# Layer 0's attention: statistics and norms of x spread over the first sequences, and the maximum of the scores taken ahead of the low half of the values

## The diff under test

VectorE took the statistics of the first 8 chunks, and of the other 56 chunks in one run ahead of its loop; now it takes those of 16, 16, 16 and 8 chunks at the ends of turns 0, 1, 2 and 3. GpSimd worked out the norms of groups 1 to 7 in turn 1; now it works out those of group g in turn 4g - 2. In every turn VectorE now takes the maximum of the scores of sequence n, and scales it, ahead of the low half of the values of n - 1.

```diff
@@ -459,9 +459,8 @@
                         pool.wait_ge(b_scaled, 2)
                     else:
                         add_bias(n - 1)
-                    if n == 1:
-                        for g in range(1, k.NC // XG):
-                            norms(g)
+                    if n * SC % XG == XG - 2 * SC and n * SC // XG + 1 < k.NC // XG:
+                        norms(n * SC // XG + 1)
                     if due(n, DIVIDED) is not None:
                         w4_divide(due(n, DIVIDED))
                     if due(n, MULTIPLIED) is not None:
@@ -528,18 +527,16 @@
                 dve.wait_ge(g_ready, 1)
                 v.tensor_scalar(gbv[:, :], gbv[:, :], k.gates[:, gate:gate + 1], None, ALU.mult).then_inc(b_scaled, 1)
                 x_low(0)
-                for n in range(XG // SC, NB):
-                    input_statistics(n)
                 for n in range(NB + 1):
-                    if on(n - 1):
-                        dve.wait_ge(vh_ready, n)
-                        v.tensor_tensor(vp[(n - 1) % 2][1][:, :], ps_v[:, :], vp[(n - 1) % 2][0][:, :], ALU.subtract).then_inc(v_ready, 1)
                     if on(n):
                         dve.wait_ge(scored, n + 1)
                         v.tensor_reduce(negmax[:, :], ps_s[:, :].rearrange("p (c t) -> p c t", c=SC), AX.X, ALU.max,
                                         negate=True).then_inc(max_found, 1)
                         dve.wait_ge(max_found, n + 1)
                         v.tensor_scalar(negmax[:, :], negmax[:, :], scale / A_SCALE, None, ALU.mult).then_inc(max_ready, 1)
+                    if on(n - 1):
+                        dve.wait_ge(vh_ready, n)
+                        v.tensor_tensor(vp[(n - 1) % 2][1][:, :], ps_v[:, :], vp[(n - 1) % 2][0][:, :], ALU.subtract).then_inc(v_ready, 1)
                     if on(n + 1):
                         x_low(n + 1)
                     if on(n - 2):
@@ -567,6 +564,8 @@
                                                op1=ALU.subtract).then_inc(pT_ready, 1)
                     if on(n - 2):
                         extremes(n - 2, k.xlow, ALU.min)
+                    for later in range((2 * n + 1) * XG // SC, min((2 * n + 3) * XG // SC, NB)):
+                        input_statistics(later)
                     if due(n, SCALED) is not None:
                         w4_scales(due(n, SCALED))
                     if due(n, ROUNDED) is not None:
```

## What the kernel has to compute

```python
def _layernorm(x, axis=-1, eps=1e-05):
    m = jnp.mean(x, axis=axis, keepdims=True)
    v = jnp.var(x, axis=axis, keepdims=True)
    return (x - m) / jnp.sqrt(v + eps)

def _L0_xattn_ref(event_f, img_f, Wq, bq, Wk, bk, Wv, bv):
    q = jnp.einsum('bnc,cd->bnd', event_f, Wq) + bq
    k = jnp.einsum('bnc,cd->bnd', img_f, Wk) + bk
    v = jnp.einsum('bnc,cd->bnd', img_f, Wv) + bv
    scale = 1.0 / jnp.sqrt(jnp.asarray(q.shape[-1], dtype=q.dtype))
    scores = jnp.einsum('bqc,bkc->bqk', q, k) * scale
    p_attn = jax.nn.softmax(scores, axis=-1)
    return jnp.einsum('bqk,bkc->bqc', p_attn, v)

# x, ctx_1024: (32, 256, 256) float32
x = x + jnp.tanh(g_xattn[0]) * _L0_xattn_ref(_layernorm(x, axis=-1), ctx_1024, L0_xattn_Wq, ...)
x = x + jnp.tanh(g_ffn[0]) * _L0_ffn_ref(_layernorm(x, axis=-1), L0_ffn_w_gate, L0_ffn_w_up, L0_ffn_w_down)
...
```

## Where the time went without the edit

| | before |
|---|---|
| median of 3 runs | 1736.49 us |
| the profiled execution | 1732.24 us |
| span of its slowest core, core 5 | 1730.5 us |
| TensorE busy | 1387.8 us (80%) |
| VectorE busy | 1287.2 us (74%) |
| ScalarE busy | 928.7 us (54%) |
| GpSimd busy | 424.7 us (25%) |
| mean granted clock of TensorE on core 5 | 0.907 |

### Profiler output for the unedited kernel

The page is one execution under the profiler, slowest core; times in us unless marked ns, Lnnn a source line. Parts: engine busy times, 40 slices in busy tenths (PEclk is TensorE's granted clock), DMA queues, the critical chain, the costliest instruction groups (busy, mean ns, idle before and its releaser), DMA issues. The chain is left out here.

```text
span 1730.5 us, 26549 instructions; the slowest of 8 cores (1717.7 to 1730.5 us)
## 1 busy us (share of the span) xinstructions
PE 1387.8 (80%) x9478; PEld 927.6 (54%) x9478; DVE 1287.2 (74%) x2320; ACT 928.7 (54%) x1496; POOL 424.7 (25%) x539
## 2 busy tenths in 40 slices
PE   3698998699899869959978479995865799566598
PEld 2576777355443334438865267873323577435355
DVE  5698889699799979857769558886984766684653
ACT  1466666577488768877824434443634343265321
POOL 5756554000000000013241137774003000103200
PEclk7799999899999979979989789997986899797799
DMA  8132221333345545678858566762400000000000
GB/s 269 51 98 62 67 69 50 122 146 146 134 134 171 182 153 177 187 253 282 297 187 269 169 191 187 196 192 90 172 1 24 14 13 2 1 1 25 1 1 25
DMA packets 107010, 208.14 MB, mean 120 GB/s; under 512 B 14208, under 2 KB 51968, under 8 KB 105856
## 3 DMA queue, kind: packets, MB, share of 16 engines
q1 hardware_dynamic: 106880, 206.45, 37.3%
HBM read 132.94 MB, written 73.40 MB: 119 GB/s over the span
## 5 line engine op out<-in xcount | busy, mean ns | idle before, releaser
L1099 PE MATMUL q4c_ps_u<-X,wuT_high 128*128 128x512 f16 x384 | 115.7, 383 | 18.4 <-PEq L72 18.4
L1099 PE MATMUL q4b_ps_u<-X,wuT_high 128*128 128x512 f16 x384 | 116.5, 385 | 8.9 <-PEq L72 5.2
L1099 PE MATMUL q4a_ps_g<-X,wgT_high 128*128 128x512 f16 x384 | 115.5, 383 | 1.2 <-ACT X L1193 1.2
L1642 PE MATMUL q4d_ps_d<-wdT_high,uq 128*128 128x256 f16 x384 | 66.4, 278 | 19.7 <-DVE uq L1587 19.7
L2369 DVE TENSOR_REDUCE hmax<-q8a_ps_h 128x2 f32<-128x1024 f32 x64 | 75.2, 1220 | 5.0 <-PE q8a_ps_h L2283 4.6
L2093 ACT ACTIVATE mlstm_E<-mlstm_ps_a 128x512 f32<-128x512 f32 x96 | 57.2, 596 | 38.4 <-PE mlstm_ps_a L2031 26.5
L1099 PE MATMUL q4b_ps_u<-X,wuT_low 128*128 128x512 f16 x192 | 73.8, 384 | 0.0
L1099 PE MATMUL q4c_ps_u<-X,wuT_low 128*128 128x512 f16 x192 | 73.5, 383 | 0.0
L1099 PE MATMUL q4a_ps_g<-X,wgT_low 128*128 128x512 f16 x192 | 73.3, 382 | 0.0
L1099 PEld LDWEIGHTS q4c_ps_u<-X,wuT_high 128*128 128x128 f16 x384 | 37.8, 99 | 64.9 <-issue 20.5
L2160 DVE TENSOR_TENSOR mlstm_C<-mlstm_ps_qk,mlstm_E 128x512 f32<-128x512 f32 x96 | 65.4, 682 | 8.2 <-PE mlstm_ps_qk L2052 6.5
(11 more groups left out here) (665 smaller groups left out, 4387.5 us busy)
## 6 DMA issues: line engine op xcount, KB each, us to landing
units<-q4a_gate SPq DMA_DIRECT2D x24, 512.0 KB, 2.6
q4b_gate<-units SPq DMA_DIRECT2D x24, 512.0 KB, 4.1
units<-q4b_gate SPq DMA_DIRECT2D x24, 512.0 KB, 4.5
q4c_prod<-units SPq DMA_DIRECT2D x24, 512.0 KB, 4.5
units<-q4c_prod SPq DMA_DIRECT2D x24, 512.0 KB, 5.3
q4d_o<-units SPq DMA_DIRECT2D x24, 512.0 KB, 6.9
values<-q4d_vp SPq DMA_DIRECT2D x32, 260.0 KB, 4.6
mlstm_va<-values SPq DMA_DIRECT2D x32, 260.0 KB, 3.4
```

Source lines behind the costliest of these rows:

```text
L1099: mm = nc.tensor.matmul(out[:, b * TB:(b + 1) * TB], weights[:, h * H0 + j * P:h * H0 + (j + 1) * P], xp[:, (part * DH + h) * TB:(part * D ...
L1642: mm = nc.tensor.matmul(ps_d[c % BANKS][:, j * D:(j + 1) * D], part_of(c * HQ4 + h // 2, o)[:, h % 2 * TB + j * P:h % 2 * TB + (j + 1) * P ...
```

## Timing with the edit

Change in run time: +4.4%.

The changed kernel takes 1814.74 us, the median of 4 runs (1812.24 to 1822.61), against 1737.86 us for the kernel before in the same comparison: a ratio of 1.0445, 95% interval 1.0405 to 1.0485. It is slower by 77 us.

What follows compares the result with a forecast made beforehand. TensorE was taken to set the pace in the steady part of layer 0's attention. -4 us at the start and +32 us over 27 sequences gave +28 us, for 1764 us, range 1746 to 1792.

Steps and rivals of the forecast that it cites:

- lead at the fifth sequence's output: Layer 0's attention, start: of the wait of about 14 us saved, only about 4 us was estimated left by the fifth sequence.
- each of the 27 turns behind it: Layer 0's attention, sequences behind the fifth: about +1.2 us each, so +32 us.
- the fall of the clock: TensorE behind the new gaps: more is lost should the clock also fall; no size given.
- The mechanism: Steady attention: the low half ends behind maximum and scaling, so the output starts about 2.1 us later, 1.7 with short scaling.
- The credit for existing waits: Ahead of the outputs: TensorE already idles 21.6 us, 0.7 us a sequence, and slower turns let VectorE catch up.
- The gain at the start: Attention's start: a wait of about 14 us falls away, but 18.38 us of statistics is paid in the first four turns.
- The rival to the forecast: Steady attention: VectorE's delays make the new order nearly free, ending at about 1726 us; chance of over 0.3% faster 0.06.

## Looking back

### Why the prediction was right in its direction and wrong in its size

| | forecast | measured |
|---|---|---|
| lead at the fifth sequence's output | 4 us ahead | 0.7 us behind |
| each of the 27 turns behind it | +1.2 us | +2.71 us |
| of this, waits | +1.2 us | +1.79 us |
| of this, the fall of the clock | no price | +0.93 us |
| the kernel | +28 us, 1764 us | +77 us, 1814.74 us |

A turn is the time from the first output matmul of one sequence to that of the next. The turns are worked out from the starts of the output's matmuls of sequences 4 and 31, counted from 0, as the median of the 8 cores: 198.4 us before, 271.6 us after, each divided by 27. To part the waits from the clock, twelve matmuls whose results nobody needs were put into TensorE's wait ahead of each output of the changed kernel; the low half came no earlier, but nearly all slow turns went, the 27 turns took 246.6 us, and the kernel 1781.03 and 1785.92 us. Waits are this filled kernel less before; the clock's share is the changed kernel less the filled one, and at least that, as some falls are left.

**The main cause.** VectorE took the maximum of the scores, and its scaling, ahead of the low half of the values. The maximum has to wait until the scores are done, and TensorE's next work, the output, waits for the low half; so a chain of maximum, scaling and low half, 2.06 to 2.10 us of TensorE's time in a plain turn (one in which VectorE does not come late from quantising weights), was put between two stretches of matmuls that had followed each other at once or within 0.21 us. In ten of the plain turns on the slowest core the granted clock fell behind this gap as well, for 1.65 us more a turn. That order alone, put into the kernel before, made it take 1814.19 us; with it taken out of the changed kernel and all else left in, the time was 1737.14 us. With VectorE's new order kept and TensorE forming the next keys ahead of the output, so that useful work lay in the wait, the ratio to the kernel before was 1.0015: what costs is that TensorE asks for the low half next.

**The mechanism was forecast rightly.** The forecast said that the output would wait for the low half behind the maximum. Its estimates of the delay, 1.7 us with a short scaling and 2.1 us with a long one, are the gaps that the trace shows: 1.69 us in the sixth to eighth sequence, where the scaling took 0.23 us, and 2.05 to 2.15 us in later plain turns.

**The credit for existing waits was the first step that failed.** The forecast took 0.7 us a sequence off the new wait, because TensorE already idled 21.6 us ahead of the outputs, and took off more because VectorE would catch up in slower turns. But that idle time was not spread over the sequences. On the slowest core 14.8 of the 21.6 us lay ahead of five outputs, those to which VectorE came late from quantising weights; ahead of 14 of the 32 there was none, and ahead of seven 0.21 us. In the plain turns hardly anything was there to take off, and the whole 2.06 us was added: with the gap filled, those of sequences 21 to 28 last 8.90 us, against a mean of 6.84 us before. The late turns gave back only a part: those of 9.60 us before lasted 10.9 us at the full clock, 1.3 us more instead of 2.06 us, as the low half had been the last step there already and only the maximum and its scaling came ahead of it. The mean was +1.79 us, not +1.2 us, 16 us in the 27 turns.

**The clock was named and left out of the sum, and that was the larger error.** The forecast said that more is lost should the clock fall, and gave it no price. More than half of the error in the turns is that: 0.93 of 1.51 us a turn, 25 us in all 27; in the whole stage 25.9 us came back when twelve unneeded matmuls kept TensorE busy in the gap. The traces of before show such falls, though not when one comes. Two outputs on the slowest core, TensorE's timeline:

```profile
160.00 1.47 PE L258 MATMUL att_ps_o<-uq 128*128 128x256 f16 x12 [2.77 <-issue]
...
223.72 2.72 PE L258 MATMUL att_ps_o<-uq 128*128 128x256 f16 x12 [2.77 <-issue]
```

and one on core 6:

```profile
73.10 1.78 PE L258 MATMUL att_ps_o<-uq 128*128 128x256 f16 x12 [2.15 <-issue]
```

Behind a gap of 2.77 us the output took 1.47 us once and 2.72 us once; on the other seven cores it took 1.47 us both times. On core 6 a gap of 2.15 us, about as long as the new ones, already had a slow output behind it, and that turn lasted 8.01 us where the slowest core's took 6.36 us: the same 1.65 us as a fall costs in the changed kernel. So the price could be read before the change, but not how often it would be paid.

**The gain at the start was also put too high.** The wait of 14 us ahead of the first turned probabilities fell away as forecast, and on the slowest core the first output started at 43.57 instead of 54.75. The 16 statistics at the end of each of the first three turns then stood ahead of the next maximum and low half, with gaps of 5.08, 6.98 and 5.79 us and slow matmuls behind each. By the fifth sequence the changed kernel was 0.7 us behind (97.06 against 96.35, medians of the 8 cores). With the old order of VectorE kept, it was 1.5 us ahead (94.86), so the spreading alone gives back almost all that it gains: VectorE's 18 us of statistics were moved from a stretch in which TensorE waited to another in which it waits. The forecast of 4 us was nearly 5 us too high.

**The rival to the forecast did not come.** It supposed that VectorE's delays are so common that the new order costs almost nothing more. In fact 21 of the 32 outputs before had a gap of at most 0.21 us ahead of them.

### What to carry to other kernels

When two operations are exchanged on an engine, look at what each one waits for and at what the others have next in their programs: an operation whose inputs are ready belongs ahead of one that still has to wait, above all if the critical engine asks for its result first. Take credit for an existing wait only in the turns in which it occurs; an average over the turns hides that most have none or next to none. And give a price to a gap on TensorE beyond its own length, from the slow matmuls that follow gaps of like length in the traces of all cores, with a range from none to all of the turns where some such gaps are followed by a fall and others not.

### What the runs showed of the hardware

A gap of 2.05 to 2.10 us in each turn of about 8.9 us was enough to lower the granted clock in some turns and not in others: on the slowest core of the changed kernel ten plain turns lasted 10.5 to 10.6 us, and three with gaps of like length 8.89 us. The slow ones were the same sequences (13 to 15, 21 to 23 and 25 to 28, counted from 0) on seven of the 8 cores; core 2 had another set (10, 15, 18, 21, 22, 27 and 28). With VectorE's new order alone, six cores had nearly that second set (15, 18, 21, 22, 27 and 28) and two the first. Within a group the output's twelve matmuls got longer by 0.3 us from turn to turn (2.13, 2.43 and 2.72 us in sequences 21 to 23 on the slowest core), and the turn behind was one without a fall, though the gap ahead of it was as long. So the length of the gap alone does not decide it; what else does was not measured. Gaps of 1.69 us in turns of 8.2 us came with no fall on any core.

A move of the work can also meet a transfer. In the changed kernel GpSimd was ready to split the context of the third sequence while the loads of x still filled the queues (the last one landed at 43.56), and sat idle until the store of the first split, issued at 35.18, had landed at 44.87. The window ahead of it (DMA engines 0.95 busy), and the split in the timeline:

```profile
36.00:42.00 6.00, 2.49 (x23) 1.96 (x21) 5.88 (x18) 2.87 (x7) 0.00 (x0) 0.92 0.95 300
```

```profile
45.03 1.26 POOL L454 TENSOR_TENSOR uq<-uq 128x512 f16<-128x512 f32 x1 [17.55 <-DMA ctx_parts<-uq]
```

Its cost on TensorE was 1.29 us ahead of the third keys. In the kernel before TensorE waited 8.12 us there, as GpSimd was busy with the norms of all groups, so this wait is far less than the one that it replaces.
